# A four-layer model on one core: the second layer's mixer, choice and gathered experts put into one phase

**Trace summary.** How to read it: one execution, slowest core, us unless ns; L and a number is a source line. 1 busy time by engine, 2 the same in 40 slices (tenths; PEclk the granted TensorE clock), 3 DMA queues, 4 the chain that set the end, 5 groups by cost and what they waited for, 6 DMA issues and landing times. The chain is left out here.

```text
span 2394.0 us, 45742 instructions
## 1 busy us (share of the span) xinstructions
PE 2039.0 (85%) x17749; PEld 1373.3 (57%) x17749; DVE 1372.4 (57%) x3507; ACT 1050.4 (44%) x2501; POOL 609.5 (25%) x714
## 2 busy tenths in 40 slices
PE   5989999977769999695737777936999999999798
PEld 2556666656656667353425455624666666666565
DVE  2027777734354444457637876134767777767577
ACT  4326566522244454221224236324666666666222
POOL 3016910011120000102862005052333333333000
PEclk9989999988769999897765559966999999999999
DMA  2054030021010000600350003220000000000000
GB/s 63 18 32 18 2 37 2 2 55 21 7 52 1 1 1 1 197 1 14 42 135 1 2 21 92 58 79 29 1 1 1 1 1 2 1 1 1 5 14 18
DMA packets 110342, 61.86 MB, mean 26 GB/s; under 512 B 65288, under 2 KB 104752, under 8 KB 108976
## 3 DMA queue, kind: packets, MB, share of 16 engines
q1 hardware_dynamic: 101728, 50.14, 9.4%
q0 software_dynamic: 7680, 8.40, 1.8%
q10 hardware_dynamic: 720, 0.40, 0.1%
HBM read 37.41 MB, written 21.50 MB: 25 GB/s over the span
## 5 line engine op out<-in xcount | busy, mean ns | idle before, releaser
L2960 ACT ACTIVATE l_prob<-l_ps,l_neg_max 128x128 f32<-128x128 f32 (+1 forms) x512 | 208.2, 419 | 45.9 <-DVE l_neg_max L3020 41.0
L1627 ACT ACTIVATE l0a_prob<-l0a_pst 128x1024 f32<-128x1024 f32 x128 | 131.0, 1024 | 119.9 <-PE l0a_pst L1545 119.9
L2845 POOL TENSOR_TENSOR l_prob<-l_prob,l_total 128x256 f32<-128x256 f32 x128 | 78.4, 612 | 370.7 <-DVE l_total L3028 370.7
L1678 DVE TENSOR_REDUCE l0a_peak<-l0a_ps 128x4 f32<-128x1024 f32 x128 | 156.2, 1221 | 15.9 <-PE l0a_ps L1540 13.9
L3016 DVE TENSOR_TENSOR l_ps<-l_ps,future 128x512 f32<-128x512 f32 x128 | 89.4, 698 | 107.3 <-PE l_ps L2891 107.3
L630 ACT ACTIVATE l0e_hidden<-l0e_ph,l0f_b 128x512 f32<-128x512 f32 x128 | 87.9, 687 | 141.5 <-PE l0e_ph L545 141.5
L1540 PE MATMUL l0a_ps<-l0a_k,l0a_q 32*128 32x256 f32 x1024 | 146.5, 406 | 3.0 <-ACT l0a_prob L1627 2.5
L1545 PE MATMUL l0a_pst<-l0a_q,l0a_k 32*128 32x256 f32 x1024 | 145.8, 400 | 0.2 <-ACT l0a_prob L1627 0.2
L555 PEld LDWEIGHTS l0e_py<-l0f_w,l0e_hidden 128*128 128x128 f32 x1024 | 119.6, 192 | 36.0 <-ACT l0e_hidden L630 32.0
L545 PE MATMUL l0e_ph<-l0f_h_ch,l0f_w 128*128 128x512 f32 x256 | 125.4, 604 | 11.9 <-PEq L43 11.9
L2846 POOL TENSOR_TENSOR l_prob<-l_prob,l_total 128x512 f32<-128x512 f32 x128 | 133.0, 1039 | 0.0
(11 more groups left out here) (510 smaller groups left out, 4816.2 us busy)
## 6 DMA issues: line engine op xcount, KB each, us to landing
l_band<-zero SPq DMA_DIRECT2D x16, 272.0 KB, 3.6
x_tok<-in_x_dram SPq DMA_DIRECT2D x2, 2048.0 KB, 7.7
l2f_w<-in_L_ffn_w_dram SPq DMA_DIRECT2D x2, 2048.0 KB, 9.6
l_rows<-l_band SPq DMA_DIRECT2D x16, 256.0 KB, 3.5
l1f_w<-in_L_ffn_W_dram SPq DMA_DIRECT2D x3, 1024.0 KB, 7.1
gd_tri<-gp_tri SPq DMA_DIRECT2D x8, 256.0 KB, 2.0
l0f_w<-gd_tri SPq DMA_DIRECT2D x8, 256.0 KB, 14.3
gd_tri<-l0f_w SPq DMA_DIRECT2D x8, 256.0 KB, 9.3
```

Of the source, the lines that this page charges most:

```text
L1627: act.activation(prob[:, (n // 2) % 2, pair, :, :].rearrange("p g t s -> p g (t s)"), pst[:, :, :, :].rearrange("p g t s -> p g (t s)"), A ...
L1678: dve.tensor_reduce(to, ps[m % 2][:, :, :, :], AX.X, ALU.max, negate=True).then_inc(max_ready, 1)
L2960: act.activation(prob[:, m % 4, h, cols], ps[m % 2][:, h, cols], ACT.Exp, bias=neg_max[:, m % 4, h, t:t + 1], accum_out=total[:, m % 4, h, ...
```

**Starting point.**

| what | value |
|---|---|
| median of 3 runs (range) | 2399.14 us (2397.96 to 2403.31) |
| the profiled execution's own time | 2395.71 us |
| its span | 2394.0 us |
| TensorE busy, whole span | 2039.0 us (85%) |
| mean granted TensorE clock | 0.887 |
| first phase, from 978 to 1100 us: TensorE, VectorE, GpSimd busy | 112.92, 61.85, 4.69 of 122 us, clock 0.94 |
| second phase, from 1101 to 1232 us: TensorE, VectorE, GpSimd busy | 73.10, 74.75, 82.30 of 131 us, clock 0.72 |
| 32 gathers: mean of one, idle before each after the first of a set | 0.99 us, 0.30 us |
| 32 scatters: mean of one, idle before each | 1.58 us, 0.30 us |
| first gather issued; last scatter issued; read-back begins | 1110.65; 1223.74; 1227.04 us |

**Computes.**

```python
# mixer of the second layer
xz = x @ w_in                       # 128 -> 2*256: xb, z
xb = silu(causal_conv(xb, conv_w) + conv_b)        # 4 taps
drive = 0.1 * (xb @ w_B)            # 16 states
h[t] = 0.9 * h[t-1] + drive[t]
out = ((h @ w_C) * silu(z)) @ w_out
# feed-forward part: each of 8 experts chooses its 512 best tokens
score = x @ Wg.T                    # [4096, 8]
for e in range(8):
    idx = top_k(score[:, e], 512)   # ties by position
    g = softmax(score[idx, e])      # over the chosen tokens
    y[idx] += g * ((silu(x[idx] @ W1[e].T) * (x[idx] @ W3[e].T)) @ W2[e].T)   # hidden 256
```

**Modification.** Both phases become one, `layer1`. The first five groups of the mixer carry the choice: four rounds in each of the first three groups, ties and places in the fourth, the first expert's list in the fifth. The sum over blocks moves from VectorE to TensorE: a round is now 32 small bf16 matmuls on the comparison itself. The remaining three groups of the mixer are cut into halves by channel, of which the first comes ahead of the experts and one is put into each of the first five experts' steps on TensorE. In PSUM the mixer and the experts now share eight tiles of 128 x 512 f32, each with a single buffer; `rows` holds two experts in place of eight, and `place` and `y` lie in SBUF that other tensors have at other times. GpSimd issues the gathers of expert e+1 ahead of the scatters of expert e.

```diff
+    EARLY = 5
+    PER = 4
+    halves = [(m, n) for m in range(EARLY, GRP) for n in range(CH)][1:]
...
+        reached = mem.sb("l1c_reached", [P, BLK, E, T], BF16)
...
+        place = st.g[:, :, :].bitcast(BF16).rearrange("p (e c) (h t) -> p e (c h) t", e=2, h=2)
...
+        rows = mem.sb("l1x_rows", [P, 2, GB, D])
...
+        y = st.xn[:, 0:2 * GB, :].rearrange("p (e j) d -> p e j d", e=2)
+        p_x = mem.psum("l1_p_x", [P, NSEQ, SEQ])
+        p_zo = mem.psum("l1_p_zo", [P, GT])
+        p_yb = mem.psum("l1_p_yb", [P, GT])
+        p_count = mem.psum("l1c_count", [P, 4 * P])
+        pt = mem.psum("l1x_pt", [P, GB, P])
+        ph1 = mem.psum("l1x_ph1", [P, GT])
+        ph3 = mem.psum("l1x_ph3", [P, GT])
+        py = mem.psum("l1x_py", [P, GB, D])
...
+                def gather(e):
+                    pool.wait_ge(token_ready, e + 1)
+                    if e >= 2:
+                        pool.wait_ge(turned, e - 1)
+                    for j in range(GB):
+                        pool.indirect_dma_start(rows[:, e % 2, j, :], None, sent[:, :], bass.IndirectOffsetOnAxis(token[:, e, j:j + 1], 0))\
+                            .then_inc(gathered[e], 16)
+
+                def scatter(e):
+                    pool.wait_ge(y_saved, e + 1)
+                    pool.wait_ge(scattered, 16 * GB * e)
+                    for j in range(GB):
+                        pool.indirect_dma_start(made[:, :], bass.IndirectOffsetOnAxis(token[:, e, j:j + 1], 0), y[:, e % 2, j, :], None,
+                                                compute_op=ALU.add).then_inc(scattered, 16)
+
+                pool.wait_ge(kept_in_dram, 32)
+                gather(0)
+                for e in range(E):
+                    if e + 1 < E:
+                        gather(e + 1)
+                    if e == 0:
+                        pool.wait_ge(y_saved, 1)
+                    scatter(e)
...
                 def count_over(n):
-                    if n < ROUNDS:
-                        pe.wait_ge(part_ready, n + 1)
-                        pe.matmul(p_count[:, 0:E * T], c.ones[:, :], part[:, :, :], start=True, stop=True).then_inc(count_ready, 1)
+                    pe.wait_ge(part_ready, n + 1)
+                    for b in range(BLK):
+                        ins = pe.matmul(p_count[:, 0:E * T], ones16[:, :], reached[:, b, :, :], start=(b == 0), stop=(b == BLK - 1))
+                    ins.then_inc(count_ready, 1)
...
+                def choose(m, k):
+                    if PER * m + k < ROUNDS:
+                        count_over(PER * m + k)
+                    if (m, k) == (EARLY - 2, 0):
+                        settle_ties()
+                    if (m, k) == (EARLY - 2, 1):
+                        first_places()
+                    if (m, k) == (EARLY - 2, 3):
+                        sums()
+                    if (m, k) == (EARLY - 1, 3):
+                        list_tokens(0)
...
+                def up(e, f):
+                    u = e * FC + f
+                    if f == 0:
+                        pe.wait_ge(xt_saved, e + 1)
+                    if u >= 1:
+                        pe.wait_ge(act_ready, u)
+                    pe.matmul(ph1[:, :], w1[:, u, :], xt[:, e % 2, :], start=True, stop=True).then_inc(h1_ready, 1)
+                    if u >= 1:
+                        pe.wait_ge(hidden_ready, u)
+                    pe.matmul(ph3[:, :], w3[:, u, :], xt[:, e % 2, :], start=True, stop=True).then_inc(h3_ready, 1)
...
                 turn_own()
                 spread_tops()
-                for m in range(GRP + 1):
-                    if m < GRP:
-                        convolve(m, 0)
+                for m in range(EARLY):
+                    convolve(m, 0)
+                    choose(m, 0)
                     if m >= 1:
-                        count_over(2 * m)
-                    if 1 <= m < GRP:
-                        project(m, 0)
+                        read_out(m - 1, 0)
+                    project(m, 0)
+                    convolve(m, 1, 0, 2)
+                    choose(m, 1)
+                    convolve(m, 1, 2, TAPS)
                     if m >= 1:
-                        read_out(m - 1)
-                    if m < GRP:
-                        convolve(m, 1)
-                    if m == GRP - 2:
-                        settle_ties()
-                    if m == GRP - 1:
-                        first_places()
-                    if m == 0:
-                        count_over(0)
-                    if m < GRP:
-                        project(m, 1)
-                    if m >= 1:
-                        count_over(2 * m + 1)
-                    if m < GRP:
-                        drive_in(m)
-                    if m == 0:
-                        count_over(1)
+                        read_out(m - 1, 1)
+                    project(m, 1)
+                    choose(m, 2)
+                    drive_in(m)
                     if m >= 1:
                         mix_out(m - 1)
-                    if m == GRP - 1:
-                        sums()
+                    choose(m, 3)
+                read_out(EARLY - 1, 0)
+                convolve(EARLY, 0)
+                project(EARLY, 0)
+                pe.wait_ge(fetched, 16 * len(fetch))
+                for e in range(E + 1):
+                    if e + 1 < E:
+                        list_tokens(e + 1)
+                    if e < E:
+                        turn(e)
+                        up(e, 0)
+                    if e < len(halves):
+                        m, n = halves[e]
+                        read_out(m - 1, n)
+                        convolve(m, n)
+                    if e == len(halves):
+                        read_out(GRP - 1, 0)
+                    if e == len(halves) + 1:
+                        mix_out(GRP - 1)
+                    if e >= 1:
+                        down(e - 1)
+                    if e < E:
+                        up(e, 1)
+                    if e < len(halves):
+                        m, n = halves[e]
+                        project(m, n)
+                        if n == CH - 1:
+                            drive_in(m)
+                            mix_out(m - 1)
+                    if e == len(halves):
+                        read_out(GRP - 1, 1)
...
+                def weigh(e):
+                    act.wait_ge(down_ready, e + 1)
+                    if e >= 2:
+                        act.wait_ge(scattered, 16 * GB * (e - 1))
+                    act.wait_ge(found_ready, e + 1)
+                    for j in range(GB):
+                        ins = act.activation(y[:, e % 2, j, :], py[:, j, :], ACT.Copy, scale=weight[:, e, j:j + 1])
+                    ins.then_inc(y_saved, 1)
...
+                for e in range(E + 1):
+                    if e < E:
+                        save_xt(e)
+                        open_gate(FC * e)
+                    if e < len(halves):
+                        m, n = halves[e]
+                        activate(m, n)
+                    if e == len(halves) + 1:
+                        save_out(GRP - 1)
+                    if e >= 1:
+                        weigh(e - 1)
+                    if e < E:
+                        open_gate(FC * e + 1)
+                    if e < len(halves):
+                        m, n = halves[e]
+                        save_z(m, n)
+                        if n == CH - 1:
+                            save_drive(m)
...
                 def count_front(n):
                     if n >= ROUNDS:
                         return
-                    step(dve.tensor_tensor(reached[:, :, :, :], score[:, :, :].unsqueeze(2).to_broadcast(wide),
-                                           thr[:, :, :].unsqueeze(3).to_broadcast(wide), ALU.is_ge))
-                    dve.tensor_reduce(part[:, :, :], reached[:, :, :, :], AX.X, ALU.add).then_inc(part_ready, 1)
+                    dve.tensor_tensor(reached[:, :, :, :], score[:, :, :].rearrange("p e b -> p b e").unsqueeze(3).to_broadcast(wide),
...
+                def build(e):
+                    build_values(e)
+                    build_places(e, 0, BLK)
 
...
+                set_up()
+                for m in range(EARLY - 2):
+                    count_front(PER * m)
+                    if m >= 1:
+                        gate_out(m - 1, 0)
+                    count_back(PER * m)
+                    count_front(PER * m + 1)
+                    count_back(PER * m + 1)
+                    count_front(PER * m + 2)
+                    if m >= 1:
+                        gate_out(m - 1, 1)
+                    count_back(PER * m + 2)
+                    count_front(PER * m + 3)
+                    scan(m)
+                    count_back(PER * m + 3)
+                find_ties()
+                gate_out(EARLY - 3, 0)
+                take_ties()
+                gate_out(EARLY - 3, 1)
+                find_places()
+                weigh_chosen()
```

(149 more changed lines are left out.)

314 lines of the change are left out of this document (81 added, 233 removed).

**Forecast.** It took TensorE to bound the mixer (13.1 us a group) and GpSimd the experts (12.8 us each), with the new order closing a loop. Experts +100 us, start -41 us, sum +59 us: 2456 us predicted, 8 in 10 between 2430 and 2478.

**Effect.** Slower: a run takes 2.4% more time than it did.

The kernel after takes 2455.72 us (median of 8 runs, 2453.85 to 2466.47), the kernel before in the same sessions 2400.70 us. The kernel became slower: the medians differ by 55.0 us (2.3%), and the ratio from all the runs is 1.024, with a 95% interval of 1.0225 to 1.0255.

A forecast was written before the change was run, and what follows sets the result against it.

The forecast's parts named there:

- The stages of the loop: Experts' section: gathers to transpose 6.4 us, transpose to weighed output 8.6, scatters 7.7, adding up to 22.7 us an expert.
- The mixer half in a step: Ahead of an expert's down projection: 3.6 us of convolution and a read-out, about 4.3 us more a step.
- the four in the sum: Experts' steps with a mixer half, put at 27 us each in 4 x 27 + 2 x 24 = 156 us.
- the six steps that were put at 156 us: Experts' section after the second expert's transpose: 4 x 27 + 2 x 24 us.
- The start: First gather issued near 1070 us instead of 1110.65, 41 us earlier, as three mixer groups (39 us) leave the stretch before.
- the 12 rounds: Added to the earlier part of the mixer: some 0.8 us more of TensorE each, about 10 us.
- From the first gather to the second transpose: Start of the experts' section: about 32 us, since two tables of 6.5 us and their lists come one after another.
- the last two sets of scatters: End of the experts' section, after the six steps: 28 us.
- The terms: Experts' section 216 us where it was 116 us, first gather 41 us earlier: +100 - 41 = +59 us.
- The way to the other side: Experts' section: GpSimd keeps 12.8 us, three mixer groups hidden but for the rounds, about 2372 us; faster by over 0.2%: 0.05.

The follow-up runs named there:

- another kernel of that session that ran as the new one: The kernel after with three buffers of rows in place of two, GpSimd's order unchanged: 2460.16 us, ratio 1.024.

**Why the prediction was right, and where its terms were off.**

The forecast was 2456 us with a range of 2430 to 2478 us; measured were 2455.7 us, where the kernel before took 2400.7 us. A step below is the time from one expert's transpose to the next one's; a mixer half is half of a mixer group, by channel, put into a step.

- **The main cause is the order in which GpSimd issues its DMAs.** The forecast said that with the gathers of expert e+1 right ahead of the scatters of expert e, the scatters wait for a result that TensorE makes only after it has transposed expert e+1, so that gathers, products and scatters add up. The runs show it. Put into the old kernel by itself, that order costs 64.4 us (2400.7 to 2465.1 us, both of one session), more than the whole change (55.0 us). Taken back in the new kernel by itself it gives 30.1 us (2425.6 us), and with tables and lists also one expert further ahead 81.3 us (2374.5 us).
- **The stages of the loop.** Forecast from the old trace: four gathers to the transpose 6.4 us, transpose to weighed output 8.6 us, four scatters 7.7 us, 22.7 us in all. In the new trace: 6.4, 9.7 and 7.7 us, 23.8 us. The middle one holds a little of the mixer (a read-out of 1.1 us); for such a step the forecast had put 24 us.
- **The mixer half in a step, forecast at 4.3 us, was mis-sized.** The steps with a half were put at 27 us; three of the four in the sum took 30.4 to 30.5 us and one 27.4 us in the profiled execution. The difference is TensorE's clock: the same eight matmuls of the convolution took 5.3 to 5.6 us in the long steps and 3.7 us in the short one, and the granted clock was 0.72 over a long step and 0.81 over the short one. So the six steps that were put at 156 us took 166.8 us.
- **The start.** The first gather was put at 1070 us and came at 1064.6 us, although the 12 rounds were taken too cheaply: I gave them 0.8 us each, 10 us; a group with four rounds took 17.4 us against 13.1 us with two of the old kind, 13 us for three groups. What the term left out is the first expert's table and list: in the old kernel the table was begun at 1102.3 us, after the mixer's last matmul had ended at 1099.7 us, and the first gather came 11 us behind that matmul; in the new one the table is built inside the fifth group and the list runs at 1062.2 us. From the first gather to the second transpose 32 us were forecast and 32.4 us measured, and for the last two sets of scatters 28 and 28.4 us.
- **How well the sum was earned.** The terms gave +59 us, which on the 2399.1 us of the old kernel makes 2458 us; the forecast named 2456 us and no reason for the 2 us between. In the profiled execution the read-back came 65.0 us later, and the medians differ by 55.0 us. That the forecast met the median to 0.3 us is luck: the start was 5 us earlier than its term, the section behind it 11 us longer, and the profiled execution 10 us above the median.
- **The way to the other side** (GpSimd keeps its pace of 12.8 us despite the mixer halves, 2372 us) did not come about in this change, but it is what the kernel does once the look-ahead is back: 2374.5 us, with steps of 10 to 17 us. So the fusion as such is worth 26 us, and the missing look-aheads, of gathers and of tables, cost 81 us.
- **What the forecast did not name** is a second loop, hidden under the first. VectorE builds the table of expert e+2 only after the last gate of expert e (its product of the expert's two hidden halves), and TensorE transposes expert e+1 only after the list from that table. I had it in the first step alone. With the gathers two ahead it holds a step at 22 to 24 us, and it is worth another 51 us (2425.6 to 2374.5 us); with tables and lists one expert further ahead but the order on GpSimd as it was, the kernel took 2451.0 us, only 5 us less by the medians (9 us less than another kernel of that session that ran as the new one), since the first loop ends last. Moving the whole mixer ahead of the experts does not help (2479.8 us), nor does a third buffer for the rows alone (2460.2 us).

**What to carry to other kernels.**

When an in-order engine both fetches for the next item and stores the last one, write down what each store waits for and whether that stands behind the fetch issued just ahead of it; if it does, all stages of an item add up, and one more fetch ahead, with its lists and tables, takes them apart. Give back one loop at a time and then both: here one fix alone gave 30 us, the other 5 to 9 us, and both together 81 us. When buffers are cut to make two phases fit into one, ask of each look-ahead whether it went with them, and whether a tile that is idle by then can hold it, as the three buffers of rows did here.

**What the runs showed of the hardware.**

The step with a mixer half takes two lengths, in the same program. Timeline of TensorE, kernel after, the convolution in the middle of a step:

```profile
1134.84 5.43 PE L1887 MATMUL l_p_x<-xn_ch,l_w_x 128*128 128x512 f32 x8
...
1194.46 3.68 PE L1887 MATMUL l_p_x<-xn_ch,l_w_x 128*128 128x512 f32 x8
```

The windows of the same two places, and of the start of the first of these steps (stretch, its length, busy time and count of TensorE's matmuls, its weight loads, VectorE, ScalarE and GpSimd, then TensorE's granted clock, DMA share and GB/s):

```profile
1127.30:1134.80 7.50, 6.79 (x12) 3.06 (x12) 0.69 (x1) 1.19 (x2) 0.00 (x0) 0.50 0.00 0
1134.80:1137.50 2.70, 2.70 (x4) 1.17 (x4) 0.69 (x1) 0.00 (x0) 0.00 (x0) 0.50 0.00 0
1137.50:1140.30 2.80, 2.80 (x8) 1.29 (x7) 0.00 (x0) 0.00 (x0) 0.00 (x0) 0.84 0.00 0
1194.40:1198.10 3.70, 3.70 (x11) 1.74 (x11) 0.69 (x1) 0.00 (x0) 0.00 (x0) 1.00 0.00 0
```

After the wait for the table (7.68 us) and the wait for the rows (4.56 us), TensorE starts at a granted clock of 0.50, which is 1.2 GHz, and has it back at 1.00, 2.4 GHz, either ahead of the convolution (the last row) or in its middle (the second and third row). Over the whole section from first gather to read-back the clock is 0.72, as it was in the experts' phase of the old kernel; with both look-aheads back it is 0.90 and the convolutions take 3.7 us. So waits cost TensorE twice. By the Trainium skill, TensorE: Matmul & The Clock Gate, section What's actually happening, the array runs at 1.2 GHz when idle and at 2.4 GHz when it has been kept busy; the rows agree. Four convolutions (5.05 to 5.59 us against 3.68 us) and the read-outs ahead of them (2.07 us against 1.13 us) come to about 10 us more than with the clock back, which is the size of the 10 us by which the profiled execution exceeds the median, and of the spread of the runs (2453.85 to 2466.47 us). The mean granted clocks of the runs go with it: 0.880 in the four of 2462 to 2466 us, 0.882 to 0.885 in the six of 2454 to 2458 us. That the faster runs have more short steps was not seen in a trace of theirs, and stays a reading.

In the kernel before, a gather fills 0.94 to 1.48 us of GpSimd's timeline (median 0.96), but its rows land 2.4 to 3.5 us after its issue (median 2.5), so whoever needs the rows waits on after the gather's slice has ended. In the kernel after, for one, the last gather for the transpose at 1239.41 us fills 1236.85 to 1237.79 us. The Trainium skill, Perfetto Trace Analysis, section DMA Instruction — SWDGE (GPSIMD), says the same of what a slice shows: it ends when the descriptors are generated, not when the data have moved.
